# Preparation of a fused graph-attention and transformer kernel: other order of loads, weight splits, score columns and sums in the first two iterations

## What was changed

Nothing of the arithmetic changes but the engine or the order in which it is done.

- SyncE issues x of group 0 before the two halves of W_heads, and each half has a semaphore.
- TensorE makes 10 products of ones (128x128, into a bank that nobody reads) before the head scores, 2 after them, and 3 at the start of iteration 1.
- ScalarE makes the high part of W_heads in two halves, one before and one after the copy of f_t; the conversions of `pick2` and `ones` come after the second. VectorE makes the low part of the first half and GpSimd that of the second.
- VectorE's making of `wf_w` and of the mask comes after the subtraction for x_t_low.
- In iteration 1 the second wh product comes before the transposes of add_p. The score columns of W_out are made in two halves, one after the transposes and one after the first gat product, in bank b4 instead of b6.
- ScalarE makes the high part of W_out without the score columns before the wh copies; VectorE makes its low part after add_p is normalised. The score columns are written to both parts by VectorE later.
- The column sums of iteration 2 come after the add scores instead of before them; VectorE reads them after its leaky and max steps.

```diff
@@ -283,9 +283,9 @@
 
-        prepared = sems("heads_t_landed heads_landed masks_landed out_landed small_landed pool_constants "
-                        "rows_cleared head_scores head_scores_copied wf_high wf_parts idents_ready mask_ready wh_high wh_low "
-                        "out_scores out_scores_copied wo_high wo_parts sums_done b1_ready small_high small_low")
+        prepared = sems("heads_t_landed heads_landed_0 heads_landed_1 masks_landed out_t_landed out_landed small_landed pool_constants "
+                        "rows_cleared head_scores head_scores_copied wf_high wf_parts idents_ready mask_ready wh_high wh_low wh_low_1 "
+                        "out_scores out_scores_high out_scores_low wo_high wo_parts sums_done b1_ready small_high small_low")
 
@@ -313,13 +313,9 @@
             sp.dma_start(stage_wt, W_headsT).then_inc(prepared["heads_t_landed"], 16)
-            for kc in range(KC):
-                sp.dma_start(stage_w.rearrange("p (k h o) -> p k h o", k=KC, h=HA)[:, kc],
-                             W_heads.rearrange("h (k p) o -> k p h o", k=KC)[kc]).then_inc(prepared["heads_landed"], 16)
-
             def body(g, live, it):
                 if it.first(1):
-                    sp.dma_start(stage_wot, W_outT).then_inc(prepared["out_landed"], 16)
+                    sp.dma_start(stage_wot, W_outT).then_inc(prepared["out_t_landed"], 16)
                     sp.dma_start(stage_wo[:, :, 0:F], W_out.rearrange("(k p) n -> p k n", p=P))\
@@ -336,6 +332,11 @@
                     sp.dma_start(x_in[:, par], xT[:, g["X"].value()]).then_inc(x_landed[par], 16)
+                if it.first(0):
+                    for kc in range(KC):
+                        sp.dma_start(stage_w.rearrange("p (k h o) -> p k h o", k=KC, h=HA)[:, kc],
+                                     W_heads.rearrange("h (k p) o -> k p h o", k=KC)[kc])\
+                            .then_inc(prepared[f"heads_landed_{kc}"], 16)
                 if "B" in live:
@@ -366,6 +367,13 @@
 
+            def keep_busy(n):
+
+                for _ in range(n):
+                    pe.matmul(bank["b4"][:, 0:P], ones, ones, start=True, stop=True)
+
+            pe.wait_ge(prepared["pool_constants"], 5)
+            keep_busy(10)
             pe.wait_ge(prepared["heads_t_landed"], 16 * 2)
@@ -374,6 +382,7 @@
             mm.then_inc(prepared["head_scores"], 1)
+            keep_busy(2)
 
@@ -391,23 +400,9 @@
                 if it.first(1):
-                    pe.wait_ge(prepared["idents_ready"], 4)
+                    keep_busy(3)
+                    pe.wait_ge(prepared["idents_ready"], 2)
                     pe.wait_ge(prepared["mask_ready"], 1)
-                if it.first(2):
-                    pe.wait_ge(prepared["wo_parts"], 1)
-                    pe.wait_ge(dve_done["gat_ready_0"], 1)
-                    for part in wo_w:
-                        for k in range(K1):
-                            mm = pe.matmul(bank["d1"][:, 0:F + 2], ones_r[:], part[:, k, :],
-                                           start=(k == 0 and part is wo_w[0]),
-                                           stop=(k == K1 - 1 and part is wo_w[1]))
-                    mm.then_inc(prepared["sums_done"], 1)
-                    pe.wait_ge(prepared["small_landed"], small_all)
-                    for fc in range(KC):
-                        for oc in range(KC):
-                            mm = pe.matmul(bank["d1"][:, 512 + fc:513 + fc], small_stage(0)[:, oc, fc * P:(fc + 1) * P],
-                                           ones[:, 0:1], start=(oc == 0), stop=(oc == KC - 1))
-                    mm.then_inc(prepared["sums_done"], 1)
                 if it.first(3):
@@ -426,6 +421,23 @@
 
+                if it.first(2):
+                    pe.wait_ge(prepared["wo_parts"], 2)
+                    pe.wait_ge(prepared["out_scores_low"], 1)
+                    pe.wait_ge(dve_done["gat_ready_0"], 1)
+                    for part in wo_w:
+                        for k in range(K1):
+                            mm = pe.matmul(bank["d1"][:, 0:F + 2], ones_r[:], part[:, k, :],
+                                           start=(k == 0 and part is wo_w[0]),
+                                           stop=(k == K1 - 1 and part is wo_w[1]))
+                    mm.then_inc(prepared["sums_done"], 1)
+                    pe.wait_ge(prepared["small_landed"], small_all)
+                    for fc in range(KC):
+                        for oc in range(KC):
+                            mm = pe.matmul(bank["d1"][:, 512 + fc:513 + fc], small_stage(0)[:, oc, fc * P:(fc + 1) * P],
+                                           ones[:, 0:1], start=(oc == 0), stop=(oc == KC - 1))
+                    mm.then_inc(prepared["sums_done"], 1)
+
                 def qk_scores(ob):
@@ -465,6 +477,9 @@
                     mm.then_inc(pe_done["ffn1_done"], 1)
+                if it.first(2):
+                    pe.wait_ge(prepared["idents_ready"], 4)
+
                 def wh2_product(b):
@@ -506,13 +521,23 @@
 
+                def out_scores(ks):
+                    for k in ks:
+                        for oc in range(KC):
+                            mm = pe.matmul(bank["b4"][:, 2 * k:2 * k + 2], stage_wot[:, oc, k * P:(k + 1) * P],
+                                           ao_cols[:, oc], start=(oc == 0), stop=(oc == KC - 1))
+                    return mm
+
                 if it.first(1):
                     pe.wait_ge(prepared["wh_low"], 1)
+                    pe.wait_ge(prepared["wh_low_1"], 1)
                 if it.first(2):
                     pe.wait_ge(prepared["b1_ready"], 1)
                 if A:
                     wh_product(0)
-
+                if it.first(1):
+                    wh_product(1)
+                if A:
                     pe.wait_ge(dve_done["add_norm"], n_a)
@@ -522,6 +547,10 @@
                         mm.then_inc(pe_done[f"p_t_done_{hp}"], 1)
+                if it.first(1):
+                    pe.wait_ge(prepared["out_t_landed"], 16 * 2)
+                    out_scores(range(K1 // 2))
+                elif A:
                     wh_product(1)
@@ -564,12 +593,7 @@
                 if it.first(1):
-                    pe.wait_ge(prepared["out_landed"], 16 * 3)
-                    for k in range(K1):
-                        for oc in range(KC):
-                            mm = pe.matmul(bank["b6"][:, 2 * k:2 * k + 2], stage_wot[:, oc, k * P:(k + 1) * P],
-                                           ao_cols[:, oc], start=(oc == 0), stop=(oc == KC - 1))
-                    mm.then_inc(prepared["out_scores"], 1)
+                    out_scores(range(K1 // 2, K1)).then_inc(prepared["out_scores"], 1)
                 if D:
@@ -655,7 +679,7 @@
             act.dma_start(ident[:], eye).then_inc(prepared["masks_landed"], 16)
-            act.dma_start(ao_cols[:], a_out).then_inc(prepared["out_landed"], 16)
+            act.dma_start(ao_cols[:], a_out).then_inc(prepared["out_t_landed"], 16)
             act.wait_ge(prepared["rows_cleared"], 2)
@@ -728,7 +752,10 @@
                 if it.first(1):
+                    act.wait_ge(prepared["out_landed"], 16)
+                    act.activation(wo_w[0][:, :, 0:F], stage_wo[:, :, 0:F], ACT.Copy).then_inc(prepared["wo_high"], 1)
                     act.wait_ge(prepared["wh_low"], 1)
+                    act.wait_ge(prepared["wh_low_1"], 1)
                 if it.first(2):
@@ -755,17 +782,16 @@
                         .then_inc(act_done["x_t_high"], 1)
+                def wh_w_high(kc):
+                    act.wait_ge(prepared[f"heads_landed_{kc}"], 16)
+                    act.activation(wh_w[0][:, kc], stage_w[:, kc * O1:(kc + 1) * O1], ACT.Copy)\
+                        .then_inc(prepared["wh_high"], 1)
+
                 if it.first(0):
                     act.wait_ge(prepared["masks_landed"], 16 * 5)
                     act.activation(ident_b[:], ident[:], ACT.Copy).then_inc(prepared["idents_ready"], 1)
                     act.activation(pick_r[:], pick_f, ACT.Copy).then_inc(prepared["idents_ready"], 1)
-
-                    act.activation(pick2_r[:], pick2_f[:], ACT.Copy).then_inc(prepared["idents_ready"], 1)
-                    act.wait_ge(prepared["pool_constants"], 5)
-                    act.activation(ones_r[:], ones, ACT.Copy).then_inc(prepared["idents_ready"], 1)
-
-                    act.wait_ge(prepared["heads_landed"], 16 * KC)
-                    act.activation(flat(wh_w[0][:], "k n"), stage_w, ACT.Copy).then_inc(prepared["wh_high"], 1)
+                    wh_w_high(0)
                 if C:
@@ -783,15 +809,17 @@
                     act.activation(gat_e[:, 0, :], at("gat_0")[:], ACT.Exp, bias=-1.0).then_inc(act_done["gat_exp_0"], 1)
-                if it.first(1):
-                    act.wait_ge(prepared["out_scores_copied"], 1)
-                    act.activation(wo_w[0][:], stage_wo, ACT.Copy).then_inc(prepared["wo_high"], 1)
                 if C:
```

(85 more changed lines are left out.)

## What the kernel has to compute

```python
def gat_heads(x, adj, W, a):           # W: [H,F,O], a: [H,2O]
    Wh = einsum('bnf,hfo->bhno', x, W)
    f1, f2 = einsum('bhno,ho->bhn', Wh, a[:, :O]), einsum('bhno,ho->bhn', Wh, a[:, O:])
    e = f1[..., :, None] + f2[..., None, :]
    e = where(e > 0, e, 0.01 * e)
    e = where(adj > 0, e, -1e9)
    return einsum('bhnm,bhmo->bhno', softmax(e), Wh)

h   = elu(gat_heads(x, adj, W_heads, a_heads))          # 4 heads of 256, joined to 1024
out = elu(gat_heads(h, adj, W_out, a_out))              # 1024 -> 256
y   = relu(out @ w1 + b1) @ w2 + b2 + out
x   = layernorm(x + layernorm(y) * ln_gamma + ln_beta)
# 8 heads of 32; scores masked where adj == 0
x   = layernorm(x + (softmax(q @ k.T / sqrt(32)) @ v) @ Wo.T + bo)
```

## Baseline

| | |
|---|---|
| median of three runs | 1150.6 us |
| the profiled execution's own time | 1149.9 us |
| its span | 1147.7 us |
| TensorE busy | 1094.7 us (95%) |
| VectorE, ScalarE, GpSimd busy | 908.8, 888.4, 387.0 us |
| TensorE busy from 0 to 10, 10 to 20, 20 to 30, 30 to 40, 40 to 50 us | 4.01, 6.82, 7.28, 7.86, 7.03 us |
| granted clock from 40 to 50 us | 0.83 of full |

### One profiled run, no edit

One profiled execution on the slowest core, in us unless ns is written; L12 is line 12 of the kernel. 1 busy time (PEld: TensorE's weight loads), 2 busy tenths in 40 slices (PEclk: granted clock), 3 DMA queues, 4 the chain that ended last, 5 costly groups with the idle time before them and its releaser, 6 DMA issues.

```text
span 1147.7 us, 27154 instructions
## 1 busy us (share of the span) xinstructions
PE 1094.7 (95%) x9688; PEld 1017.5 (89%) x9688; DVE 908.8 (79%) x2735; ACT 888.4 (77%) x2733; POOL 387.0 (34%) x496
## 2 busy tenths in 40 slices
PE   5889999999999999999999999999999999999874
PEld 5778999999999999999999999999999999999863
DVE  2557788888888888888888888888888888888754
ACT  4457778888877887888778788877878887787664
POOL 1233244232333424233343323334333333432421
PEclk9999999999999999999999999999999999999987
DMA  8000000000000000000000000000000000000000
GB/s 268 20 19 20 20 2 29 29 29 29 28 27 3 24 27 27 27 27 27 11 16 27 27 27 27 27 20 8 27 27 27 27 27 27 0 18 20 10 11 28
DMA packets 27874, 32.34 MB, mean 28 GB/s; under 512 B 2694, under 2 KB 23434, under 8 KB 27578
## 3 DMA queue, kind: packets, MB, share of 16 engines
q1 hardware_dynamic: 27184, 31.47, 8.9%
q10 hardware_dynamic: 650, 0.34, 0.1%
HBM read 23.41 MB, written 8.39 MB: 28 GB/s over the span
## 4 chain that ended last, share of the span: by engine, by line
PE 91%; DVE 4%; ACT 2%; issue 1%; DMA 0%; POOL 0%; ACTq 0%; POOLq 0%; DVEq 0%
PE b L383 40%; PE d L383 15%; PE d L560 10%; PE d L534 5%; PE b L646 3%; PE d L436 3%; PE b L625 3%; PE b L523 2%; PE b L580 1%; PE b L599 1%; PE b L421 1%; PE b L424 1%; PE b L419 1%; PE b L487 1%; PE b L374 1%
## 5 line engine op out<-in xcount | busy, mean ns | idle before, releaser
L717 ACT ACTIVATE qk_p<-d,qk_max 128x128 f32<-128x128 f32 x512 | 179.3, 411 | 2.5 <-DVE qk_max L978 2.5
L879 POOL TENSOR_TENSOR h_res<-h_res,b_r 128x256 f32<-128x256 f32 x64 | 46.6, 748 | 304.2 <-ACT h_res L708 304.2
L383 PE MATMUL b<-wo_w_high,gat_gp_high 128*128 128x258 f32 x512 | 144.9, 283 | 2.5 <-DVE add_p L965 2.5
L856 POOL TENSOR_TENSOR vare<-mv,eps 128x2 f32<-128x2 f32 x96 | 62.2, 648 | 250.9 <-DVE mv L942 250.9
L383 PE MATMUL b<-wo_w_high,gat_gp_low 128*128 128x258 f32 x512 | 144.4, 282 | 0.0
L383 PE MATMUL b<-wo_w_low,gat_gp_high 128*128 128x258 f32 x512 | 144.1, 282 | 0.0
L727 ACT ACTIVATE wh<-d 128x1024 f32<-128x1024 f32 x64 | 65.6, 1025 | 93.2 <-PE d L383 93.2
L904 POOL TENSOR_TENSOR gat_gp_low<-gat_g,gat_gp_high 128x1024 fp32r<-128x1024 f32 x32 | 77.1, 2409 | 165.5 <-ACT gat_gp_high L803 165.5
L978 DVE CUSTOM_DVE_ANT_0 d<-d,mask 128x128 f32<-128x128 f32 x512 | 130.3, 328 | 2.0 <-issue 2.0
L560 PE MATMUL d<-add_pt,wh 128*128 128x128 f32 x1024 | 128.0, 278 | 3.2 <-ACT wh L727 3.2
L560 PEld LDWEIGHTS d<-add_pt,wh 128*128 128x128 f32 x1024 | 119.2, 192 | 10.6 <-issue 9.9
(11 more groups left out here) (182 smaller groups left out, 3576.6 us busy)
## 6 DMA issues: line engine op xcount, KB each, us to landing
x_in<-in_xT SPq DMA_DIRECT2D x32, 256.0 KB, 3.2
x_res<-in_x SPq DMA_DIRECT2D x32, 256.0 KB, 3.2
out_x<-out_s SPq DMA_DIRECT2D x32, 256.0 KB, 2.2
gat_g<-in_W_headsT SPq DMA_DIRECT2D x1, 1024.0 KB, 5.2
wh<-in_W_heads SPq DMA_DIRECT2D x2, 512.0 KB, 7.9
qk_p<-in_W_outT SPq DMA_DIRECT2D x1, 1024.0 KB, 11.1
shared<-in_W_out SPq DMA_DIRECT2D x1, 1024.0 KB, 13.5
qk_pt<-in_w SPq DMA_DIRECT2D x2, 256.0 KB, 9.0
```

Source lines behind the costliest of these rows:

```text
L383: mm = pe.matmul(dst, lhs[a][k], rhs[b][k], start=(k == 0 and i == 0), stop=(k == n - 1 and i == 2))
L717: a = act.activation(qk_p[:, r, ob, b, :], at(f"qk_scores_{half}")[:, j * P:(j + 1) * P], ACT.Exp, bias=mx[:, j:j + 1], scale=-1.0, accum_ ...
L856: pool.tensor_tensor(vare[:], var, eps[:], ALU.add).then_inc(vare_ready, 1)
L879: p = pool.tensor_tensor(h_res[:, b], h_res[:, b], b2_r[:], ALU.add)
```

## Expected

It took the first 50 us as bound by a chain through all engines, not TensorE's throughput. Gains of 7.6 + 0.7 + 1.1 + 1.0 = 10.4 us gave 1140.2 us, range 1137.0 to 1144.0.

## On the chip

Run time went down by 1.0%.

The changed kernel took 1138.18 us (median of four runs, 1137.5 to 1140.64), against 1150.08 us for the kernel before on the same chip: a ratio of 0.9899, 95% interval 0.9876 to 0.9922, or 11.9 us less. The profiled execution took 1137.51 us, next to the shortest of the four.

A forecast was written before the change was run, and what follows sets the result against it.

The forecast's parts named there:

- Waits of 7.6 us that needed work can fill: TensorE's waits before the transposes (2.1 us), first gat product (1.2), column sums (2.2) and first wh2 product (2.1) get filled: 7.6 us.
- 0.7 us of the sums' rate: The 16 column sums, 3.47 us, would take about half at full rate; 0.7 us counted, as VectorE must finish before wh2.
- The wait ahead of wh2: The first wh2 product waits 2.1 us for add_p; the column sums now stand there, all 2.1 us counted as gained.
- A filled wait is worth its own length: Each of TensorE's four waits was counted at its measured length, 2.1, 1.2, 2.2 and 2.1 us.
- x_t_low no longer in front of f_t: 1.1 us: The f_t product's 2.1 us wait behind the x_t_low subtraction shrinks; wf weights still come after, so 1.1 us.
- the ones ahead of the head scores: 1.0 us: Ten products of ones may raise the clock before the 32 head scores; 3.5 us at stake, 1.0 counted.
- The 15 products of ones cost nothing: The 15 small products of ones on TensorE stand in waits and cost nothing.
- The other side, that W_out lands late and holds up the wh copy: Late W_out or later half of W_heads makes gat and all behind wait: 1151.5 us; chance of slower 0.02.

## Review

### Why the prediction was right in its time, and which steps were off

The forecast was 1140.2 us with a range of 1137.0 to 1144.0; the kernel took 1138.2, down from 1150.1. **The main cause is that work that TensorE must do anyway now stands in its waits between the first add scores and the first wh2 product.** That part took 31.5 us before and 23.3 after. Idle time in it fell from 7.8 to 2.0 us, and busy time from 23.7 to 21.3, mostly as the column sums run at full rate. Taking back three of these moves (the order of the second wh product and of W_out's score products, the place of the column sums, the early low part of W_out) left 2.3 of the 11.9 us (1147.2 us, ratio 0.9986, 0.9972 to 1.0001); in its trace 1.2 us of the loss lie ahead of the add scores, where these moves do not act.

- *Waits of 7.6 us that needed work can fill, plus 0.7 us of the sums' rate.* Right in the sum, 8.3 us against 8.2 measured, partly by luck, as two errors of 0.8 us cancel. The wait ahead of wh2 did not vanish: 1.3 us remain, as VectorE must finish its second leaky step. In return the sums gained 1.55 us (3.47 to 1.92) instead of the 0.7 counted. That VectorE would hold wh2 back was foreseen, but it was taken off the sums' gain and not off the wait ahead of wh2.
- *A filled wait is worth its own length.* This undervalues the waits, as the clock behind them was left out. With the second wh product alone put behind the transposes, waits of 1.4 and 1.2 us open, and the kernel takes 1144.3 us: 7.6 us of gain lost by the medians, 6.3 by the ratios. In its trace the wh product takes 5.34 us instead of 2.8 and the wh2 products 7.48 instead of 6.00, at a granted clock of 0.50 (26 to 30 and 46 to 48 us). With the 32 score products undivided the kernel takes 1142.7 us. With three of the moves taken back and products of ones put into the waits this opens, nothing comes back (1147.1 us with the ones, 1147.2 without), and in the trace the clock fell at 32 us while TensorE was busy with the narrow score products. In that kernel ones did not do what needed work does. But seven of them held up the column sums by up to 1.75 us and the wait of 1.2 us ahead of gat stayed open, so how much of the gain is a clock that stays high, and how much the filled time itself, is not separated by it.
- *x_t_low no longer in front of f_t: 1.1 us; the ones ahead of the head scores: 1.0 us.* The mechanisms were right, the second size was off: it was counted at 1.0 us and gave 2.9 in the profiled pair. The part before the add scores shrank by 3.9 us instead of 2.1, since the head scores took 4.14 us instead of 7.00 and ScalarE's preparation did not bind behind them (it copied f_t at 12.40 us, as soon as the product had ended at 12.36). That is a lucky execution of the kernel, as said below. Without any ones the kernel takes 1142.1 us; with x loaded behind W_heads it takes 1139.9, and x_t_low and the weights behind it then set the start of the f_t product (13.5 us instead of 11.3). Either alone falls short.
- *The 15 products of ones cost nothing.* No cost can be read in the trace. Those in the first wait end at 5.96 us, just ahead of the loads. The f_t product's first matmul starts at 11.14, 0.06 us behind the weights it needs (11.08). The add scores' first weights load at 13.46, 0.22 us behind f_t's low part (13.24); before the change, with no ones there, it was 0.23.
- *The other side, that W_out lands late and holds up the wh copy.* It did not happen. ScalarE took the high part of W_out at 20.22 us with no wait, and the first gat product started at 25.30, 11.8 us behind the add scores, against 13.5 before.

The Trainium skill's page "TensorE: Matmul & The Clock Gate", section "What's actually happening", says that the number of products a kernel runs at the low clock differs from run to run. The traces here agree: with the same ten ones ahead of them, the 32 head scores took from 4.14 to 6.99 us in nine profiled executions (median 5.29). The profile of the changed kernel that the sums above come from shows the shortest of them, 1.15 us below the median, so that much of its 3.9 us at the start is luck.

Not settled is what makes the clock fall between 25 and 46 us. It fell behind waits, and it fell in full activity during narrow products; but the same 32 score products, in the same order, kept their full rate in one profile (3.48 us) and lost it in another (4.48). No run separates waits and narrow products from the moment at which they come. Taken back one at a time, the moves lost 1.2 us (column sums), 2.6 (low part of W_out), 6.0 (score products undivided) and 7.6 (wh product late) of the gain; by the ratios it is 2.3, 2.9, 4.9 and 6.3. That is more together than the 9.6 us lost when all were taken back at once, so the shares of the moves are not additive, and they hold the luck of the head scores too: 2.8 us of it in the profile with the score products undivided.

### What to carry to other kernels

In a prologue that is a chain across engines, list the waits of the matrix engine and the preparation work it still owes, and put the second into the first; cut long pieces of that work so they fit. Judge a wait by its own length plus what a fallen clock may cost behind it: 2.6 us of opened waits lost 6 to 8 us here. Products of ones ahead of the first needed work can pay (3 to 4 us of the gain were lost without them). Ones in later waits brought nothing here, and where a wait turns out shorter than expected they hold up the work behind them. Before a small move is judged by one trace, take off what differs between the traces ahead of it.

### What the runs showed of the hardware

- The granted clock can fall while TensorE is busy. With three moves taken back and ones in the waits it stood at 0.99 from 28 to 32 us with 4.00 of 4.00 us busy and at 0.50 from 32 on, in the 32 products of two columns. In the changed kernel it stood at 1.00 from 8 to 9 us, 0.60 on the mean from 9 to 10 and 0.50 from 10 on; it fell in the head scores, which have the same form. That is 1.2 GHz instead of 2.4, and the f_t product behind it took 1.11 us for four products, against 0.58 later. It does not always fall there: with three moves taken back and no ones in the waits the same 32 products took 3.48 us at 1.00.
- At the start of an execution the record of the granted clock is not to be trusted. The kernel before shows 1.00 from 6 to 13 us, while its head scores come every 219 ns; the same form at 32.83 us comes every 109 ns. Without any ones it shows 1.00 until 42 us, while the first products of wh come every 0.43 us until 25.5 and every 0.23 from 26 on.
- GpSimd took 2.91 us for the low half of one part of W_heads (128x1024), VectorE 1.23 us for the other part.
- Runs of one kernel differ by up to 5.6 us (1141.84 to 1147.48 with the wh product late), as much as some of the moves that were measured. That the clock's place in time makes this difference is likely from the traces but not shown, as each kernel has one.
